# The first cross attention's softmax sums: one 128-column block for a pair of blocks, quotients spread by a product

## The edit

The sums of a pair of blocks now go into one block of 128 columns: `summask` puts each head's sum of either block on a row of its own, and TensorE makes these products for both blocks after the second one's values. One reciprocal over 128 columns follows; a product with `spread` puts each quotient on the 8 channels of its head, in bank 7, as a new job ("spread") at the start of every odd `b`; ScalarE copies the result to SBUF (`c_wide`), and VectorE multiplies the contexts by it straight into `c_cT`, at the end of its turn. ScalarE's pass that added the values' bias is gone: that bias goes once through the output weights at the start of the stage and is added to the output bias (`c_bias`). The exponentials have three buffers in place of two. On TensorE `turn_shifted(2 * b)` now stands ahead of `values(b - 1)`. Two small constant tables are loaded as well. The hunks that declare and load those tables are left out here.

```diff
...
@@ -404,8 +408,10 @@
-        X = signals("x0", "full7 free7 scored sc_free negated peak soft turned exped val_full val_free raw cT biased "
-                    "init zeroed shift")
+        X = signals("x0", "full7 free7 scored sc_free negated peak soft turned exped val_full inverse cT biased "
+                    "init zeroed shift bias_in")
         x0_scope = ExitStack()
         x0_in = [signal("x0_even_landed"), signal("x0_odd_landed")]
         WIN, STEP = 27, 25
...
@@ -417,9 +423,11 @@
...
-        c_pT = sb("x0_pT", [P, 2, 4, 3, S], scope=x0_scope)
-        c_over = sb("x0_over", [P, 2, S], scope=x0_scope)
-        c_raw = sb("x0_raw", [P, 2, 2, S], scope=x0_scope)
+        c_pT = sb("x0_pT", [P, 3, 4, 3, S], scope=x0_scope)
+        c_over = sb("x0_over", [P, S], scope=x0_scope)
+        c_wide = sb("x0_wide", [P, 2 * S], scope=x0_scope)
+        c_vb = sb("x0_value_bias", [P, P], scope=x0_scope)
+        c_bias = sb("x0_bias", [P, C], scope=x0_scope)
         c_cT = sb("x0_cT", [P, 2, GN], scope=x0_scope)
         c_shift = sb("x0_shift", [P, NB], scope=x0_scope)
         c_mask = sb("x0_mask", [P, NB, SK], scope=x0_scope)
...
@@ -431,12 +439,16 @@
         X_LAST = NB + 7
         def jobs7(b):
             G, i = divmod(b, GB)
-            jobs = ((("q", G + 1), ("k", G + 1)), (("V0", G + 1), ("V1", G + 1)), (("out", G - 1), ("V2", G + 1)),
-                    (("renew", G - 2), None))[i]
+            first, second = ((("q", G + 1), ("k", G + 1)), (("V0", G + 1), ("V1", G + 1)),
+                             (("out", G - 1), ("V2", G + 1)), (("renew", G - 2), None))[i]
             made = ("q", "k", "V0", "V1", "V2")
-            return [job if job and (0 < job[1] < NG if job[0] in made else 0 <= job[1] < NG) else None for job in jobs]
+            first, second = [job if job and (0 < job[1] < NG if job[0] in made else 0 <= job[1] < NG) else None
+                             for job in (first, second)]
+            m = b // 2 - 1
+            return ("spread", m) if b % 2 and 0 <= m < NB // 2 else None, first, second
         USE7 = {(what, 0): n for n, what in enumerate(("q", "k", "V0", "V1", "V2"))}
         for b_ in range(X_LAST):
...
@@ -467,6 +479,12 @@
                     for i in range(GB):
                         ins = e.matmul(ps[:, 7, i * C:(i + 1) * C], c_cT[:, G % 2, i * S:(i + 1) * S], W("x0_o"),
                                        start=True, stop=True)
+                elif what == "spread":
+                    m = G
+                    e.wait_ge(X.inverse, m + 1)
+                    for par in range(2):
+                        ins = e.matmul(ps[:, 7, par * S:(par + 1) * S], spread[:, par, :], c_over[:, :],
+                                       start=True, stop=True)
                 else:
                     e.wait_ge(normed, NORMED["x0"] + G + 1)
                     ins = turn(e, 7, x_tile(G))
...
@@ -500,19 +518,26 @@
                 e.wait_ge(X.exped, 2 * b + 2)
                 if i == 0:
                     e.wait_ge(X.free7, USE7["V2", G] + 1)
-                if b >= 2 and b % 2 == 0:
-                    e.wait_ge(X.val_free, b // 2)
-                for summing in range(2):
-                    at = (2 * (b % 2) + summing) * S
-                    for T in range(3):
-                        for g in range(4):
-                            ch = slice(32 * g, 32 * g + 32)
-                            ins = e.matmul(ps[ch, 6, at:at + S],
-                                           xmask[:, 4 if T else 3, ch] if summing else c_V[:, G % 2, T, i, ch],
-                                           c_pT[:, b % 2, g, T, :], start=T == 0, stop=T == 2)
+                par = b % 2
+                if b >= 2 and par == 0:
+                    e.wait_ge(X.cT, b // 2)
+                for T in range(3):
+                    for g in range(4):
+                        ch = slice(32 * g, 32 * g + 32)
+                        ins = e.matmul(ps[ch, 6, par * S:(par + 1) * S], c_V[:, G % 2, T, i, ch], c_pT[:, b % 3, g, T, :],
+                                       start=T == 0, stop=T == 2)
+                if par:
+                    for of in range(2):
+                        for T in range(3):
+                            for g in range(4):
+                                ins = e.matmul(ps[32 * g:32 * g + 32, 6, 2 * S:3 * S], summask[:, int(T > 0), of, :],
+                                               c_pT[:, (b - 1 + of) % 3, g, T, :],
+                                               start=of == 0 and T == 0, stop=of == 1 and T == 2)
                 ins.then_inc(X.val_full, 1)
             e.wait_ge(L.later, LATER)
+            e.wait_ge(X.init, 3)
+            e.matmul(ps[:, 6, 0:C], c_vb[:, :], W("x0_o"), start=True, stop=True).then_inc(X.bias_in, 1)
             job7("q", 0)
             job7("k", 0)
             keep_busy(e, 3, 16)
...
@@ -521,18 +546,20 @@
             for what in ("V0", "V1", "V2"):
                 job7(what, 0)
             for b in range(X_LAST):
-                first, second = jobs7(b)
+                shares, first, second = jobs7(b)
                 if 0 <= 2 * b - 1 < NU:
                     turn_shifted(2 * b - 1)
+                if shares:
+                    job7(*shares)
                 if first:
                     job7(*first)
                 if b + 1 < NB:
                     scores(2 * b + 2)
                     scores(2 * b + 3)
+                if b < NB:
+                    turn_shifted(2 * b)
                 if 0 <= b - 1 < NB:
                     values(b - 1)
-                if b < NB:
-                    turn_shifted(2 * b)
                 if second:
                     job7(*second)
...
@@ -560,19 +587,19 @@
                 e.tensor_reduce(c_m[:, u % 2, :], c_r[:, u % 3, :].rearrange("p (h k) -> p h k", h=8), AX.X,
                                 ALU.min).then_inc(X.peak, 1)
-            def pair_of_sums(m):
-                return ps[:, 6, :].rearrange("p (b t q) -> p b t q", b=2, t=2)
             def inverse_sums(m):
                 e.wait_ge(X.val_full, 2 * m + 2)
-                e.reciprocal(c_over[:, :, :], pair_of_sums(m)[:, :, 1, :]).then_inc(X.raw, 1)
+                if m:
+                    e.wait_ge(X.full7, USE7["spread", m - 1] + 1)
+                e.reciprocal(c_over[:, :], ps[:, 6, 2 * S:3 * S]).then_inc(X.inverse, 1)
             def contexts(m):
-                e.wait_ge(X.raw, m + 1)
-                if m >= 2:
-                    e.wait_ge(X.cT, m - 1)
-                e.tensor_tensor(c_raw[:, m % 2, :, :], pair_of_sums(m)[:, :, 0, :], c_over[:, :, :],
-                                ALU.mult).then_inc(X.val_free, 1)
+                G = m // 2
+                e.wait_ge(X.free7, USE7["spread", m] + 1)
+                if G >= 2:
+                    e.wait_ge(X.full7, USE7["out", G - 2] + 1)
+                q0 = 2 * S * (m % 2)
+                e.tensor_tensor(c_cT[:, G % 2, q0:q0 + 2 * S], ps[:, 6, 0:2 * S], c_wide[:, :], ALU.mult).then_inc(X.cT, 1)
             def add_up(G):
                 n = USE7["out", G] + 1
...
@@ -584,6 +611,10 @@
             e.tensor_scalar(qbias[:, :], col("xq_b"), Q_FACTOR, None, ALU.mult).then_inc(X.init, 1)
             e.tensor_scalar(kbias[:, :], picks[:, 2:6], col("xk_b"), None, ALU.mult).then_inc(X.init, 1)
+            e.tensor_scalar(c_vb[:, :], ones, col("xv_b"), None, ALU.mult).then_inc(X.init, 1)
+            e.wait_ge(X.bias_in, 1)
+            e.wait_ge(L.later, LATER)
+            e.tensor_tensor(c_bias[:, :], ps[:, 6, 0:C], rows[:, 0, :], ALU.add).then_inc(X.init, 1)
             e.wait_ge(L.mask, 16)
             for b in range(X_LAST):
                 G, i = divmod(b, GB)
...
@@ -599,12 +630,12 @@
                     inverse_sums(m)
                 if b < NB:
                     negative(2 * b)
-                if paired:
-                    contexts(m)
                 if b < NB:
                     masked(2 * b + 1)
                     lowest(2 * b)
                     negative(2 * b + 1)
+                if paired:
+                    contexts(m)
                 if i == 2 and 0 <= G - 1 < NG:
                     add_up(G - 1)
...
@@ -636,6 +667,10 @@
                         src = ps[rows_j, 7, :].rearrange("p (b g j d) -> p b g j d", b=GB, g=4, j=4)
                         dst = c_V[rows_j, s, int(what[1]), :, :].rearrange("p b (g j d) -> p b g j d", g=4, j=4)
                         ins = e.copy(dst[:, :, :, j, :], src[:, :, :, j, :])
+                elif what == "spread":
+                    if G:
+                        e.wait_ge(X.cT, G)
+                    ins = e.copy(c_wide[:, :], ps[:, 7, 0:2 * S])
                 else:
                     ins = e.copy(x_T[:, group(G), :], bank4(7))
                 ins.then_inc(X.free7, 1)
...
@@ -643,19 +678,10 @@
             def exponentials(u):
                 b, half = divmod(u, 2)
                 e.wait_ge(X.turned, u + 1)
-                if b >= 2:
```

(44 more changed lines are left out.)

## The computation

```python
def _L0_xattn_ref(decoder_output, encoder_output, mask, wq_w, wq_b, wk_w, wk_b, wv_w, wv_b, wo_w, wo_b):
    H, KEY_SIZE = 16, 8
    q = decoder_output @ wq_w + wq_b
    k = encoder_output @ wk_w + wk_b
    v = encoder_output @ wv_w + wv_b
    ...  # each split into 16 heads of 8
    score = jnp.einsum('bhqd,bhkd->bhqk', q, k) / jnp.sqrt(KEY_SIZE)
    score = score * mask
    score = jnp.where(score == 0, NEG_INF, score)      # -1e9
    alignment = jax.nn.softmax(score, axis=-1)
    context = jnp.einsum('bhqk,bhkd->bhqd', alignment, v)
    return context.transpose(0, 2, 1, 3).reshape(b, -1, 128) @ wo_w + wo_b

x = _layernorm(x + _L0_attn_ref(x, ...))
x = _layernorm(x + _L0_xattn_ref(x, ctx_1024, mask, ...))
x = _layernorm(x + _L0_ffn_ref(x, ...))
...  # and the second layer
```

## Baseline

| | before |
|---|---|
| time, median of 3 runs | 1369.26 us (1368.27 to 1371.95) |
| the profiled execution's own time | 1366.94 us |
| its span in the trace | 1365.1 us |
| TensorE busy, share of the span | 1006.4 us, 74% |
| VectorE busy | 763.5 us, 56% |
| ScalarE busy | 556.6 us, 41% |
| GpSimd busy | 612.9 us, 45% |
| mean granted TensorE clock | 0.83 of full speed |

### Its profile

How to read it: one execution, slowest core, us unless ns; L and a number is a source line. 1 busy time by engine, 2 the same in 40 slices (tenths; PEclk the granted TensorE clock), 3 DMA queues, 4 the chain that set the end, 5 groups by cost and what they waited for, 6 DMA issues and landing times. The chain is left out here.

```text
span 1365.1 us, 32769 instructions
## 1 busy us (share of the span) xinstructions
PE 1006.4 (74%) x12748; PEld 822.7 (60%) x12748; DVE 763.5 (56%) x2116; ACT 556.6 (41%) x1077; POOL 612.9 (45%) x793
## 2 busy tenths in 40 slices
PE   8957888887584499999916698999999984118730
PEld 3434566665373299999915587888888863115420
DVE  3666688889596833333376644545555533762215
ACT  3334455554321077777703233545545451005410
POOL 0003456556331457776622524545545420056864
PEclk9977899999755589999956868989999896558865
DMA  9002100100010011111142100101111000002334
GB/s 392 36 1 84 48 25 25 48 2 2 1 34 29 6 38 47 47 48 45 42 123 93 66 2 3 36 7 40 40 40 40 18 18 16 0 6 41 41 31 129
DMA packets 42360, 61.01 MB, mean 45 GB/s; under 512 B 5330, under 2 KB 34517, under 8 KB 40801
## 3 DMA queue, kind: packets, MB, share of 16 engines
q1 hardware_dynamic: 31968, 45.78, 9.8%
q0 software_dynamic: 10240, 13.12, 4.8%
HBM read 44.21 MB, written 15.20 MB: 44 GB/s over the span
## 5 line engine op out<-in xcount | busy, mean ns | idle before, releaser
L971 DVE TENSOR_REDUCE x_peak<-ps 128x4 f32<-128x308 f32 x256 | 110.8, 472 | 139.7 <-PE ps L870 139.3
L868 PE MATMUL ps<-x_kB,x_qT 32*128 32x256 f32 x512 | 133.2, 460 | 20.8 <-issue 16.4
L697 POOL TENSOR_TENSOR x_d<-x_r,x_m 128x648 f32<-128x648 f32 x64 | 106.0, 1656 | 83.5 <-DVE x_m L560 83.5
L890 PE MATMUL ps<-x_qT,x_kB 32*128 32x128 f32 (+1 forms) x1280 | 131.0, 328 | 1.9 <-ACT x_pT L1084 1.9
L149 POOL TENSOR_SCALAR veps<-mv 128x4 f32<-128x4 f32 x64 | 14.7, 229 | 257.1 <-DVE mv L144 257.0
L1080 ACT ACTIVATE x_pT<-ps 128x512 f32<-128x512 f32 x128 | 76.3, 596 | 101.6 <-PE ps L893 100.4
L1587 DVE TENSOR_TENSOR tile_h<-tile_g,ps 128x512 f32<-128x512 f32 x72 | 49.5, 687 | 120.5 <-PE ps L1533 120.5
L890 PEld LDWEIGHTS ps<-x_qT,x_kB 32*128 32x128 f32 (+1 forms) x1280 | 103.3, 198 | 2.8 <-ACT x_pT L1084 2.2
L1614 POOL DMA_INDIRECT moe_y<-tile_y,rt_dst x72 | 73.0, 1014 | 47.9 <-issue 31.3
L648 ACT ACTIVATE x_pT<-ps 128x768 f32<-128x768 f32 x64 | 51.9, 812 | 100.0 <-PE ps L494 99.9
L868 PEld LDWEIGHTS ps<-x_kB,x_qT 32*128 32x128 f32 x512 | 65.5, 202 | 34.8 <-issue 32.5
(11 more groups left out here) (351 smaller groups left out, 2677.0 us busy)
## 6 DMA issues: line engine op xcount, KB each, us to landing
x_ctx<-ctx_win SPq DMA_DIRECT2D x8, 768.0 KB, 4.3
x_ctx<-ctx_rep SPq DMA_DIRECT2D x8, 720.0 KB, 4.9
moe_y<-moe_y SPq DMA_DIRECT2D x16, 256.0 KB, 3.3
expert_w<-w_T SPq DMA_DIRECT2D x3, 1024.0 KB, 6.9
x_T_sb<-x_T SPq DMA_DIRECT2D x2, 1024.0 KB, 7.8
x_tok_sb<-x_tok SPq DMA_DIRECT2D x1, 2048.0 KB, 14.2
expert_w<-gate_T SPq DMA_DIRECT2D x1, 2048.0 KB, 20.5
expert_w<-up_T SPq DMA_DIRECT2D x1, 2048.0 KB, 24.6
```

What stands on the lines that cost most here:

```text
L697: e.tensor_tensor(c_d[:, u % 2, :, :, 0:WIN], windows(u), c_m[:, u % 2, :].unsqueeze(1).unsqueeze(3).broadcast_to([P, 3, 8, WIN]), ALU.sub ...
L868: e.matmul(to[:, :, 0:64].rearrange("p j (t k) -> p j t k", t=2), q_g, first, start=True, stop=True)
L890: e.matmul(ps[0:rows_T, 2 + g, at * S:(at + 1) * S], keys_of(a_kB[:, G % 2, i, :], g, T), a_qT[32 * g:32 * g + 32, G % 2, i * S:(i + 1) * ...
L971: e.tensor_reduce(a_peak[:, b % 2, g, 4 * att:4 * att + 4], ps[:, QUERY_BANKS[u % 3], 0:4 * SK].rearrange("p (j k) -> p j k", j=4), AX.X, ...
```

## Timing with the edit

The kernel now needs 1.3% more time.

The kernel became slower: 1383.82 us (median of 4 runs, 1379.38 to 1386.29) against 1368.87 us of the kernel before, measured beside it. By these medians that is 15 us more. The ratio of the two kernels' fast runs is put at 1.0133, with a 95% interval of 1.0093 to 1.0174, which is 13 to 24 us; it is a little above the quotient of the two medians, 1.0109. The profiled execution took 1382.46 us, its span is 1380.6 us.

The account below looks back on a forecast made before the run. In the first cross attention VectorE was taken as busiest (26.81 of 30 us), TensorE close behind (24.56), each waiting for the other. Net 16 x 0.55 = 9 us, plus under 1 us at the start, gave 1378 us, range 1362 to 1386.

Parts of the forecast that it names:

- halving the reciprocal saves 14 us of VectorE if nothing else moves: First cross attention, VectorE: reciprocal over 128 columns estimated at 0.88 us, against 1.76 over 256; 16 pairs save 14 us.
- The opposite case: VectorE's order hides the added waits and most of the 14 us stays saved: 1357 us; faster was given 0.24.
- the reciprocal begins 1.7 us later and ends 0.8 us later: Each pair: sums follow a transpose and take twice 0.84 us; with 0.88 saved, some 0.8 us later unless VectorE has other work.
- the next job and the scores come 0.83 + 0.54 = 1.4 us later, because the copy stands behind an exponential: Shared bank, at the key copies: ScalarE's exponential (0.83 us), then the spread's copy (0.54) delay next job and scores.
- in the other pair, part is hidden; together 0.55 us more per pair, 9 us: VectorE has little slack in the pair meeting the keys; the other hides part of the delay; 16 x 0.55 = 9 us.
- under 1 us for the bias product at the start: Start of the stage: the added product of the values' bias costs under 1 us, once.

## Looking back

### Why the prediction was right about the sign and wrong about the size

The forecast was 1378 us, 9 us slower; the kernel took 1383.82 us, 15 us slower by the medians and 13 to 24 us by the interval of the ratio. The sign was right, and so was the place where the time is lost, the shared PSUM bank 7. The size was not: the time lies near the slow end of the stated range, 1362 to 1386 us, and the loss is about twice the one forecast.

**The main cause.** The change gives each pair of blocks one more job in PSUM bank 7, whose jobs each wait until the one before has been copied out. With this job alone added to the old kernel it took 1380.71 us (ratio 1.0112, interval 1.0050 to 1.0173); with the spread moved out of bank 7 into columns of bank 6 that nobody reads any more the changed kernel took 1372.73 us (1.0051, 1.0026 to 1.0077). TensorE's waits for copies out of bank 7, between 150 and 360 us of the traces, were 6.4 us in the old kernel, 15.6 us in the changed one and 6.6 us with the spread in bank 6. Where TensorE's clock did not fall, four blocks took 26.9 us in the old kernel, 28.5 to 29.0 us in the changed one, 28.5 us with the job alone and 27.5 us with the spread in bank 6. The scores came 1.14 us behind the keys' copies in the old kernel, 2.32 us in the changed one and 1.15 us with the spread in bank 6. The Trainium skill, "Perfetto Trace Analysis", section Optimizing Tensor Performance (Matmuls), advises that independent groups of products rotate through PSUM banks so that one's copying out overlaps the next one's products. The trace agrees: in bank 6 the spread's product ran while the keys were copied out of bank 7, and that was worth 11 us.

**Step: halving the reciprocal saves 14 us of VectorE if nothing else moves.** VectorE's time was saved, the kernel's was not. With nothing but half of the reciprocal left out, and so half of the contexts undivided, the old kernel took 1368.25 us, a ratio of 1.0005 (0.9972 to 1.0038). VectorE was the busiest engine of the stage, but its masks wait in every turn for TensorE's scores, and the 12.8 us saved reappeared as 14.7 us more of that waiting. TensorE itself waits for others: in that run 27.4 us for GpSimd's differences and 6.4 us for the keys' copies (23.6 and 6.4 us in the old kernel). The Trainium skill, the same page, section Identifying the Most-Contended Engine, names the engine with the highest occupancy as the one to optimize first. Here VectorE was that engine, busy 26.81 of 30 us, and a shorter instruction on it gave nothing, so the measurement decides. The opposite case that the forecast allowed, 1357 us with the saving kept, rested on the same wrong belief.

**Step: the reciprocal begins 1.7 us later and ends 0.8 us later.** It did wait longer, 13.9 us against 0.5 us, but this is not where the 15 us went. With the old order of transposes and values put back, its wait fell to 5.6 us and the kernel took 1389.8 us; 6.8 us of waiting for the copy of the spread had come in. With the spread in bank 6 the same old order took 1369.99 us against 1372.73 us, so the late sums may cost some 3 us. In the pair whose spread meets the copying of the keys, the spread did not wait for the quotients: they were ready at 296.09 us of the trace, and the keys' copies held the bank until 297.91.

**Step: the next job and the scores come 0.83 + 0.54 = 1.4 us later, because the copy stands behind an exponential.** The sum was near, 1.2 us at the keys (2.32 less 1.14), but its parts were wrong there: the exponential ran beside the spread's product. What came in was that product (0.71 us), which the sum had left out, and its copy (0.37 us), with short gaps.

**Step: in the other pair, part is hidden; together 0.55 us more per pair, 9 us.** This is the term that was mis-sized: a group of four blocks has two pairs, one whose spread meets the copying of the keys and one that does not, and the forecast took part of the delay as hidden by slack of VectorE in the second. Between six starts of the keys' copies a group of four blocks took 27.45 us before ((308.95 - 171.72) / 5) and 29.70 us after ((324.76 - 176.28) / 5): 2.25 us more per group, 1.1 us per pair, twice the forecast. (Over the whole stage it is 16.3 us, 1.0 us per pair, with the longer start in it.) Against the kernel with the spread in bank 6, at full clock, the pair that meets the keys lost 0.9 us from reciprocal to reciprocal (14.82 against 13.91) and the other one still 0.5 us (14.12 against 13.62), 0.7 us per pair for the bank alone. The rest has two parts: some 0.3 us per pair between the kernel with the spread in bank 6 and the old one (27.5 against 26.9 us per group), and the clock, whose falls made a group 1.35 us longer or more in the changed kernel against 0.94 us in the old one.

**Step: under 1 us for the bias product at the start.** Too low, by the traces, of one execution each. From the stage's first VectorE instruction to the first mask it took 10.0 to 10.7 us in the three profiled kernels without that product and 11.5 to 12.8 us in the five with it.

What stays open: with the spread in bank 6 a group still took 27.5 us at full clock against 26.9 us in the old kernel. The sums of both blocks, now 1.49 us in one place instead of 0.84, stand ahead of the keys' product in TensorE's order, and the difference of 0.65 us fits; that was not tried by itself. Nor was it tried whether the spread in bank 7 can be placed so that neither the scores nor the contexts wait for it: moved behind the scores, with the contexts left where they stand, the kernel took 1387.72 us.

### What to carry to other kernels

Before shortening an instruction on the busiest engine, read what ends that engine's idle time: where it also waits in every turn for another engine, the saving may only lengthen that wait, and one run with nothing but the shorter instruction tells. A helper product with its own copy is priced by the queue that it joins, here a bank whose jobs go one at a time, not by its 0.7 us; first look for columns that nobody reads any more, in a bank that nobody waits for.

### What was not expected of the hardware

The reciprocal took 0.96 us over 128 columns and 1.76 us over 256: half the columns save 0.80 us, not 0.88, while a multiply over 256 columns took 0.41 us.

The falls of TensorE's granted clock to 0.50 of full speed, its 1.2 GHz level, lasted 3.4 us each in the old kernel as in the changed one, and came in three of the five groups counted above in either. They are no measure of the loss: the kernel with the spread's job behind the scores had none in its five groups and was among the slowest, 1387.72 us. A fall at about 238.8 to 242.2 us of the changed kernel followed a wait of 1.54 us for the keys' copies, and hit just the products that VectorE waited for: the first values' product took 1.88 us instead of 1.16, the scores 1.41 instead of 0.80. The old kernel's group with a fall was 0.94 us longer, the changed kernel's 1.35 us and more. What sets off a fall was not tried.
